# Feed-forward with seven block products in place of eight, a ring of PSUM banks, and the down product in four groups

**Profile.** How to read it: one execution, slowest core, us unless ns; L and a number is a source line. 1 busy time by engine, 2 the same in 40 slices (tenths; PEclk the granted TensorE clock), 3 DMA queues, 4 the chain that set the end, 5 groups by cost and what they waited for, 6 DMA issues and landing times.

```text
span 2530.0 us, 28475 instructions
## 1 busy us (share of the span) xinstructions
PE 2314.6 (91%) x9936; PEld 1844.6 (73%) x9936; DVE 1233.3 (49%) x1567; ACT 1209.3 (48%) x1955; POOL 784.7 (31%) x599
## 2 busy tenths in 40 slices
PE   4777888888888887899999999999999999999999
PEld 3655666666666665688888888888888888888887
DVE  6889998999889982315115115115115115114112
ACT  5878888888888973323223223223223223222221
POOL 4334444444445533231231221231230230330220
PEclk9887999999999998899999999999999999999999
DMA  3010111111112114323232232222223223223211
GB/s 100 17 31 20 38 59 51 51 51 54 59 51 70 42 42 139 111 84 90 64 92 84 63 92 83 72 83 85 83 71 92 76 71 96 72 71 96 70 48 59
DMA packets 166326, 175.97 MB, mean 70 GB/s; under 512 B 13616, under 2 KB 103728, under 8 KB 166192
## 3 DMA queue, kind: packets, MB, share of 16 engines
q1 hardware_dynamic: 166192, 174.12, 22.4%
HBM read 140.52 MB, written 33.55 MB: 69 GB/s over the span
## 4 chain that ended last, share of the span: by engine, by line
PE 59%; DVE 0%; ACT 0%; DMA 0%; issue 0%; SPq 0%; ACTq 0%
PE gate_ps L1218 6%; PE up_ps L1220 6%; PE gate_ps L1220 6%; PE up_ps L1218 6%; PE up_ps L1219 6%; PE gate_ps L1219 6%; PE down_ps L1247 6%; PE down_ps L1249 6%; PE down_ps L1248 6%; PE turn_ps L1211 1%; DMA xt<-x 0%; DVE xt L1364 0%; DVE xT_lo L1371 0%; DVE bn L1354 0%; DVE mv L1358 0%
## 5 line engine op out<-in xcount | busy, mean ns | idle before, releaser
L1181 POOL TENSOR_TENSOR w_lo<-w_in,w_hi 128x512 fp32r<-128x512 f32 x176 | 224.2, 1296 | 1101.6 <-ACT w_hi L1277 1101.6
L1381 DVE TENSOR_TENSOR hid<-up_ps,gated 128x512 f32<-128x512 f32 x176 | 121.8, 692 | 823.6 <-PE up_ps L1220 822.7
L1299 ACT ACTIVATE gated<-gate_ps 128x512 f32<-128x512 f32 x176 | 105.2, 598 | 667.3 <-PE gate_ps L1220 667.2
L346 PE MATMUL acc_ps<-mix_hi,w_hi 128*128 128x512 f32 x768 | 322.3, 420 | 88.2 <-DVE G L797 43.2
L275 POOL TENSOR_TENSOR mix_lo<-mixed,mix_hi 128x512 fp32r<-128x512 f32 x192 | 275.5, 1444 | 396.3 <-ACT mix_hi L482 396.3
L348 PE MATMUL acc_ps<-mix_hi,w_lo 128*128 128x512 f32 x768 | 313.5, 408 | 0.0
L347 PE MATMUL acc_ps<-mix_lo,w_hi 128*128 128x512 f32 x768 | 313.3, 408 | 0.0
L1218 PE MATMUL gate_ps<-xT_hi,w_hi 128*128 128x512 f32 x704 | 278.8, 396 | 2.8 <-DVE xT_lo L1371 2.8
L1247 PE MATMUL down_ps<-w_hi,hid_hi 128*128 128x512 f32 x704 | 279.7, 397 | 0.0
L1220 PE MATMUL gate_ps<-xT_hi,w_lo 128*128 128x512 f32 x704 | 278.5, 396 | 0.0
L1219 PE MATMUL gate_ps<-xT_lo,w_hi 128*128 128x512 f32 x704 | 278.5, 396 | 0.0
(11 more groups left out here) (126 smaller groups left out, 4092.1 us busy)
## 6 DMA issues: line engine op xcount, KB each, us to landing
w_in<-w SPq DMA_DIRECT2D x264, 256.0 KB, 3.4
xres<-x SPq DMA_DIRECT2D x112, 256.0 KB, 2.9
xin<-x SPq DMA_DIRECT2D x64, 256.0 KB, 2.8
xt<-x SPq DMA_DIRECT2D x32, 512.0 KB, 4.2
out<-xout SPq DMA_DIRECT2D x64, 256.0 KB, 3.2
x<-xout SPq DMA_DIRECT2D x48, 256.0 KB, 2.0
vv<-x SPq DMA_DIRECT2D x16, 256.0 KB, 2.9
x<-xin SPq DMA_DIRECT2D x16, 256.0 KB, 2.0
```

What stands on the lines that cost most here:

```text
L346: pe.matmul(acc_ps[:, g, :], hi, mix_hi[:, c, :], start=(c == 0), stop=False)
L1181: g_.tensor_tensor(w13_lo[:, f % R, n], w13_in[:, f % 2, n], w13_hi[:, f % R, n].bitcast(F32), ALU.subtract).then_inc(w13_low, 1)
```

**Starting point.**

- time of the profiled execution: 2531.75 us
- its span: 2530.0 us
- TensorE matmul busy: 2314.6 us (91%), 9936 instructions
- VectorE busy: 1233.3 us (49%)
- ScalarE busy: 1209.3 us (48%)
- GpSimd busy: 784.7 us (31%)
- chain that ended last: TensorE 59%
- mean granted TensorE clock: 0.973

**Reference program.**

```python
x = L0_attn_x                                  # 4 x 2048 x 512, float32
x = x + time_mixing(layernorm(x), ...)         # not touched by the change
x = x + ffn(layernorm(x), w1, w3, w2)

def ffn(inputs, w1, w3, w2):                   # 8 experts, 512 -> 1408 -> 512
    x = inputs.reshape(B, E, C, D)             # expert e has 256 tokens of each batch: 1024 in all
    gate = einsum('becd,edf->becf', x, w1)
    up = einsum('becd,edf->becf', x, w3)
    h = silu(gate) * up
    return einsum('becf,efd->becd', h, w2).reshape(B, T, D)
```

**Change tried.** Gate and up of a chunk are one product of blocks: the tokens in two halves, the contraction of 512 in two halves, and w1 and w3 side by side. The change computes it by seven block products of half the contraction, on four sums of weight blocks (GpSimd, a chunk ahead, in a tile of their own) and four sums of token blocks (VectorE, once per expert). The seven results are put together by additions on VectorE. All PSUM outputs of TensorE (products, transposes, down sums) take turns in a ring of six banks; two more banks hold the hidden values. The down product runs in four groups of chunks within the expert (after chunks 3, 6, 8 and 10), and VectorE adds each group's eight tiles to an accumulator in SBUF. The loop over the experts is written out. The diff, cut to its core; functions that it removes stand in the section above.

```diff
 def feed_forward(nc, sem, x2, w1, w3, w2, out, B, S):
...
-    NH = N // T
-    R = 3
-    LN_AT = (0, 1, 3, 4)
+    H = C // 2
+    RING, W2RING = 4, 3
+    NF = E * FC
+    PG1X11, PG2X21, PU2T4, PS1T1, PS3T3, PS4X22, PS2T2 = range(7)
+    ORDER = (PG1X11, PG2X21, PS4X22, PS2T2, PS3T3, PU2T4, PS1T1)
+    BANKS = 6
+    AFTER = {3: (0, 1, 2), 6: (3, 4, 5), 8: (6, 7), 10: (8, 9, 10)}
+    LATE = (3, 6)
+    TURNS = {2: (0, 1), 3: (2, 3), 6: (4, 5), 7: (6, 7)}
+    GROUPS = list(AFTER.values())
+    def units():
+        for n in range(NT):
+            yield "turn", 0, n
+        for e in range(E):
+            for f in range(FC):
+                for j in ORDER:
+                    yield "product", e * FC + f, j
+                    if e + 1 < E and j == PS3T3:
+                        for n in TURNS.get(f, ()):
+                            yield "turn", e + 1, n
+                if f in AFTER:
+                    for n in range(NT):
+                        yield "down", (e, GROUPS.index(AFTER[f])), n
...
-        w13_in = sb("w13_in", [P, 2, 2, C, P])
-        w13_hi = sb("w13_hi", [P, R, 2, C, P], F32R)
-        w13_lo = sb("w13_lo", [P, R, 2, C, P], F32R)
+        w13_in = sb("w13_in", [P, 2, 4, H, P])
+        w13_sum = sb("w13_sum", [P, 4, H, P])
+        w13_hi = sb("w13_hi", [P, 2, 7, H, P], F32R)
+        w13_lo = sb("w13_lo", [P, 2, 7, H, P], F32R)
...
+        xf = sb("xf", [P, 7, H, T])
+        x_hi = sb("x_hi", [P, 7, H, T], F32R)
+        x_lo = sb("x_lo", [P, 7, H, T], F32R)
+        first = sb("first", [P, T])
+        base = sb("base", [P, T])
+        gated = sb("gated2", [P, T])
+        up = sb("up", [P, 2, T])
+        hid_hi = sb("hid_hi", [P, RING, 2, T], F32R)
+        hid_lo = sb("hid_lo", [P, RING, 2, T], F32R)
+        acc = sb("acc", [P, NT, D])
+        ring_ps = [psum(f"ring_ps{n}", [P, T]) for n in range(BANKS)]
+        hid_ps = [psum(f"hid_ps{n}", [P, T]) for n in range(2)]
...
+            def weight_sums(k):
+                if not exists(k):
+                    return
+                w, s = w13_in[:, k % 2], w13_sum
+                pool.wait_ge(w13_loaded[k % 2], 64 * (k // 2 + 1))
+                if k > 0:
+                    pool.wait_ge(s31_low, k)
+                g_.tensor_tensor(s[:, 1], w[:, 1], w[:, 0], ALU.subtract).then_inc(s3_made, 1)
+                g_.tensor_tensor(s[:, 0], w[:, 0], w[:, 3], ALU.add).then_inc(s1_made, 1)
+                pool.wait_ge(s3_made, k + 1)
+                g_.tensor_tensor(s[:, 3], w[:, 3], s[:, 1], ALU.subtract).then_inc(s2_made, 1)
+                pool.wait_ge(s2_made, k + 1)
+                g_.tensor_tensor(s[:, 2], w[:, 2], s[:, 3], ALU.subtract).then_inc(s4_made, 1)
+            def weights_low(k):
+                if not exists(k):
+                    return
+                w, hi, lo = w13_in[:, k % 2], w13_hi[:, k % 2], w13_lo[:, k % 2]
+                pool.wait_ge(w_high, k + 1)
+                g_.tensor_tensor(lo[:, 0:3], w[:, 1:4], hi[:, 0:3].bitcast(F32), ALU.subtract).then_inc(w_low, 1)
+                pool.wait_ge(s_high, k + 1)
+                g_.tensor_tensor(lo[:, 5:7], w13_sum[:, 2:4], hi[:, 5:7].bitcast(F32), ALU.subtract).then_inc(s42_low, 1)
+                g_.tensor_tensor(lo[:, 3:5], w13_sum[:, 0:2], hi[:, 3:5].bitcast(F32), ALU.subtract).then_inc(s31_low, 1)
...
+            for e in range(E):
                 for f in range(FC):
+                    k = e * FC + f
+                    for late in LATE:
+                        if f == late + 1:
+                            low_w2(k - 1)
+                    if f == FC - 1:
+                        low_w2(k)
+                    weights_low(k + 1)
+                    if f == FC - 1 and e + 1 < E:
+                        for j in LOW_POOL[:2]:
+                            tokens_low(e + 1, j)
+                    weight_sums(k + 2)
+                    if f == FC - 1 and e + 1 < E:
+                        for j in LOW_POOL[2:]:
+                            tokens_low(e + 1, j)
+                    if f not in LATE and f < FC - 1:
+                        low_w2(k)
...
+            def free_bank(unit):
+                n = PLACE[unit] - BANKS
+                if n < 0:
+                    return
...
+            def multiply(k, j):
+                e, f = divmod(k, FC)
+                if f == 0:
+                    if j in LOW_DVE:
+                        pe.wait_ge(x_low_dve, len(LOW_DVE) * e + LOW_DVE.index(j) + 1)
+                    else:
+                        pe.wait_ge(x_low_pool, len(LOW_POOL) * e + LOW_POOL.index(j) + 1)
+                pe.wait_ge(w_low if j in (PG1X11, PG2X21, PU2T4) else s42_low if j in (PS4X22, PS2T2) else s31_low, k + 1)
+                free_bank(("product", k, j))
+                for c in range(H):
+                    hi, lo = w13_hi[:, k % 2, j, c], w13_lo[:, k % 2, j, c]
+                    pe.matmul(bank(k, j)[:], hi, x_hi[:, j, c], start=(c == 0), stop=False)
+                    pe.matmul(bank(k, j)[:], hi, x_lo[:, j, c], start=False, stop=False)
+                    mm = pe.matmul(bank(k, j)[:], lo, x_hi[:, j, c], start=False, stop=(c == H - 1))
+                mm.then_inc(product, 1)
...
+            def down(e, g, tiles, part):
+                group = GROUPS[g]
+                for n in tiles:
+                    if part[0] == group[0]:
+                        free_bank(("down", (e, g), n))
+                    half, cols = n // (NT // 2), slice(n % (NT // 2) * P, (n % (NT // 2) + 1) * P)
+                    for f in part:
+                        k = e * FC + f
+                        pe.wait_ge((hid_low1, hid_low2)[half], k + 1)
+                        pe.wait_ge(w2_low, k + 1)
+                        hi, lo = hid_hi[:, k % RING, half, cols], hid_lo[:, k % RING, half, cols]
+                        pe.matmul(down_bank(e, g, n)[:], hi, w2_hi[:, k % W2RING, :], start=(f == group[0]), stop=False)
+                        pe.matmul(down_bank(e, g, n)[:], hi, w2_lo[:, k % W2RING, :], start=False, stop=False)
+                        mm = pe.matmul(down_bank(e, g, n)[:], lo, w2_hi[:, k % W2RING, :], start=False,
+                                       stop=(f == group[-1]))
+                    if part[-1] == group[-1]:
+                        mm.then_inc(down_summed, 1)
+            pe.wait_ge(id_made, 1)
+            for n in range(NT):
+                turn(0, n)
+            for e in range(E):
                 for f in range(FC):
+                    k = e * FC + f
+                    for j in ORDER:
+                        multiply(k, j)
+                        if e + 1 < E and j == PS3T3:
+                            for n in TURNS.get(f, ()):
+                                turn(e + 1, n)
+                    if f in AFTER:
+                        g = GROUPS.index(AFTER[f])
+                        if f in AFTER[f]:
+                            down(e, g, range(4), AFTER[f][:-1])
+                            down(e, g, range(4), AFTER[f][-1:])
+                            down(e, g, range(4, NT), AFTER[f])
+                        else:
+                            down(e, g, range(NT), AFTER[f])
...
+            def weights_high(k):
+                if not exists(k):
+                    return
+                act.wait_ge(w13_loaded[k % 2], 64 * (k // 2 + 1))
+                if k >= 2:
+                    act.wait_ge(product, summed(k - 2, PU2T4))
+                f_(w13_hi[:, k % 2, 0:3], w13_in[:, k % 2, 1:4], ACT.Copy).then_inc(w_high, 1)
+            def high_s(k):
+                if not exists(k):
+                    return
+                act.wait_ge(s4_made, k + 1)
+                if k >= 2:
+                    act.wait_ge(product, summed(k - 2, PS1T1))
+                f_(w13_hi[:, k % 2, 3:7], w13_sum[:], ACT.Copy).then_inc(s_high, 1)
...
+            def tokens_high(e, j):
+                if j in (PG1X11, PG2X21, PS4X22):
+                    act.wait_ge(xf_made, (e + 1) * NT)
+                else:
+                    act.wait_ge({PS2T2: t2_made, PS3T3: t3_made, PS1T1: t1_made, PU2T4: t4_made}[j], e + 1)
+                if e > 0:
+                    act.wait_ge(product, summed(e * FC - 1, j))
+                f_(x_hi[:, j], xf[:, j], ACT.Copy).then_inc(x_high, 1)
+            def copy_first(k):
+                act.wait_ge(product, summed(k, PG1X11))
+                if k > 0:
+                    act.wait_ge(up1_made, k)
+                    act.wait_ge(up2_made, k)
+                f_(first[:], bank(k, PG1X11)[:], ACT.Copy).then_inc(first_copied, 1)
+            def silu(k, half):
+                act.wait_ge((gate1_made, gate2_made)[half], k + 1)
+                f_(hid_ps[half][:], hid_ps[half][:], ACT.Silu).then_inc((silu1_made, silu2_made)[half], 1)
+            def hidden_high(k, half):
+                act.wait_ge((hid1_made, hid2_made)[half], k + 1)
+                if k >= RING:
+                    act.wait_ge(down_summed, down_done(k - RING))
...
```

(248 more changed lines are left out.)

340 lines of the change are left out of this document (125 added, 215 removed).

**Forecast.** The prediction took TensorE to bound the feed-forward. From 2531 us it subtracted 123 for removed matmuls and added 25 for waits inside experts and 5 for the start, giving 2438 us, range 2408 to 2500.

**After the run.** Faster: a run takes 3.7% less time than it did.

| | before | after |
|---|---|---|
| time, median of 4 runs each | 2531.91 us (2530.27 to 2534.12) | 2438.63 us (2434.27 to 2440.37) |
| span of the profiled execution | 2530.0 us | 2438.6 us |
| last matmul of the time mixing ends at | 1006.7 us | 1008.2 us |
| from there to the first product of the feed-forward | 18.1 us | 33.2 us |
| from there to the first product of the second chunk | 36.0 us | 48.8 us |

The ratio of the times is 0.963, with a 95% interval of 0.9618 to 0.9642. The lower rows of the table are counted in the timelines of TensorE.

A forecast was written before the change was run, and what follows sets the result against it.

The forecast's parts named there:

- the added work keeps up: Per feed-forward chunk, VectorE needs 9 us, GpSimd 8.4 and ScalarE about 6, all fitting within TensorE's 9.8 us, two barely.
- the slack that the forecast named: Four times an expert, the down product gives the other engines 5.6 us for each of its chunks to catch up.
- The way to a slower kernel that was named: Feed-forward loop GpSimd, ScalarE, GpSimd, after VectorE's chain, takes 12 us a chunk, not 9.8; about 2550 us; slower 0.07.
- The term for waits inside the experts: 2 us of waiting at each expert's third and fourth chunk, 1 to 2 us at its end: about 25 us.
- The term for the start: Feed-forward start grows by some 5 us: eight token tiles, their four sums and the casts precede the first products.
- the main term: In the feed-forward's products, 528 matmuls fewer on TensorE at 0.233 us each, 123 us off the path setting the end.

**Why the prediction came out where it did, and which of its terms were off.**

**The main cause is as forecast: 528 matmuls fewer on an engine that had no gap.** Before, TensorE was busy 1170 of 1170 us in the long stretch of the feed-forward, at 0.233 us a matmul; the seven products take 42 matmuls a chunk in place of 48, and 528 x 0.233 is 123 us. With 528 matmuls put back, and nothing else undone, the kernel took 2548.25 us, 109.6 us more than the changed kernel and 15.7 us more than the kernel before; an expert in the middle then takes 187.7 us beside 187.2 before and 174.2 after the change. The 13.6 us between 109.6 and 123.2 are losses of the changed kernel that the longer chunks hide: some 12 us at the transposes and 1.4 us at the start. Writing out the loop over the experts, alone, gave 2533.66 us beside 2532.52: nothing.

**That the added work keeps up held, but the room that the forecast gave it is missing in three chunks of an expert.** The forecast gave VectorE 9 us a chunk and GpSimd 8.4 against TensorE's 9.8. With a third of the products' matmuls left out, so that TensorE no longer set the pace everywhere, VectorE took 8.96 us for a chunk with neither the table load nor sums of tokens, and GpSimd 8.65. But VectorE took 11.1 us for each of the two chunks of an expert with the table load and the normalization, and 10.6 us for the tenth, where it also makes two sums of the next expert's tokens. So in three of the seven chunks that no down product follows, VectorE takes more than TensorE's 9.8 us. That this costs TensorE so little in the changed kernel fits the slack that the forecast named, the chunks with a down product, in which the others catch up. No wait of TensorE in the changed kernel is for weights or a bank. The way to a slower kernel that was named, a loop of GpSimd's sums, ScalarE's cast and GpSimd's low parts that takes 12 us in each chunk, is not there. The run with a third left out gave 158 us, where the matmuls left out are 287 us: TensorE's waits grew by 89 us, 32 of them for GpSimd's low parts of weights, and its granted clock was 0.98 in the mean in place of 1.00, some 24 us by estimate.

**The term for waits inside the experts, 25 us, was too large and in the wrong place.** The forecast put it at the third and fourth chunk, where table loads delay the weights' copies, and at each expert's end. None of TensorE's waits is for those copies, and none comes at an expert's end. The table load delays the normalization of the next expert's tokens, and with it their transposes: one wait in the third and one in the seventh chunk of each of seven experts, 14 waits of 0.45 to 0.82 us, 7.4 us in all. With the transposes moved one product later the kernel took 2430.46 us, 8.2 us less, and the 14 waits were gone. What the experts lose in all is 17 us, as the sum below shows.

**The term for the start, 5 us, was too small by some 9 us.** The first product comes 33.2 us after the time mixing where it came after 18.1, and the second chunk begins after 48.8 us where it began after 36.0; since a chunk now has six matmuls fewer, 1.4 us, that is 12.8 + 1.4 = 14.2 us lost. The forecast named the reason, eight token tiles, four sums and the casts ahead of the first product, but gave the 5 us without adding up their durations, and it left out two things. VectorE and GpSimd slowed each other: three of four low parts on VectorE took 3.4 us each beside GpSimd's, and 1.22 us with GpSimd held back until they were done. That alone gained nothing (2438.95 us beside 2438.63). And more than one chain ends at nearly the same point: with GpSimd held back, with the low parts of the token blocks that need no sum made first, and with one product of the first chunk run twice, the second chunk began after 49.1, 49.8 and 49.0 us. In the first two of these TensorE waited 3.0 us there for GpSimd's low parts of the second chunk's weights. In the changed kernel itself these were ready only 1.15 us before they were needed (1055.85 and 1057.00 us). So the start is not set by VectorE's sums alone. Which share of the 14.2 us each chain would give up if both were shortened wasn't tried.

**The sum was right to 1 us by luck, because two errors met; that it came near is owed to the main term.** Between the two profiled spans 91.4 us went. The removed matmuls give 123.2; the start takes back 14.2; the transposes with the gaps around them take 1.7 us more in each of seven experts (5.8 us where it was 4.1), 12 in all; what else is missing in each of the seven, 15.4 - 13.0 - 1.7 = 0.7 us, takes 5; the time mixing ended 1.5 us later. That leaves 90.5 of the 91.4. The forecast took back 25 + 5 = 30 us; measured were 12 + 5 inside the experts and 14 at the start. What the 5 us inside the experts are was not traced.

**What to carry to other kernels.**

Where one engine has no gap, work that is taken from it is worth nearly its full duration (here 109.6 of 123 us came back when it was put back), and work added to others costs little as long as each keeps up with that engine; count the slowest repeat (here the chunk with the table load, 11.1 us) and where the slack is that makes up for it, not the typical one. A start is a race of several chains: shortening one shows nothing while another ends at the same time, so look there for the time at which the steady pace begins, not for the first instruction. A short wait at a fixed place in every repeat can be cured by moving the waiting instruction one step later in its engine's order: here that gave 8.2 us for one line in two places.

**What the runs showed of the hardware.**

Operations of VectorE with both inputs in SBUF slow down while GpSimd works, and those with one input in PSUM don't: at the start 128x1024 elements took 1.22 us alone, 2.2 to 2.3 us beside GpSimd's low parts of weights and 3.4 us beside its low parts of tokens, while the 128x512 sums with an input in PSUM took 0.69 us in both kernels, though GpSimd's busy share of the long stretch went from 21% (247 of 1170 us) to 59% (629 of 1070 us). The Trainium skill, GPSIMD Engine Reference, section Specifications, says that GpSimd shares its SBUF interfaces with VectorE, with contention for instructions that have two SBUF inputs; the trace agrees, with up to 2.8 times the duration (3.40 us in place of 1.22) as its price.

In these rows the two engines took turns, and the one that began first all but kept its time. Each of VectorE's three slowed low parts ended 1.08 us behind the GpSimd operation that it had met (1043.53 and 1044.61 us, 1046.85 and 1047.93, 1050.17 and 1051.25), and GpSimd's three took 2.52, 3.35 and 3.35 us, where they took 2.4 us each in the run that held them back until VectorE had finished. Inside the experts GpSimd can be the one that loses: a sum of VectorE at 1196.33 us kept its 1.22 us, and GpSimd's 128x512 operation that began 0.07 us behind it took 2.30 us where 1.30 is usual.

A table load took 1.28 us and nothing more: the logarithm starts 0.01 us behind its end (1305.76 us behind 1304.47 + 1.28). The Trainium skill, ScalarE: Activation LUTs, section What ACT_TABLE_LOAD costs, gives about 1283 ns for the load, which the trace shows, and about 1380 ns of draining for every switch of sets, which this trace doesn't show around its table loads; the measurement decides.

At the start of the changed kernel TensorE's granted clock fell twice. It was 0.50, the lower level of 1.2 GHz, from 1015 to 1030 us, after the engine had stood still from 1008.2 us on; its transposes ran at that level from 1020.0 us. It was back at 1.00 from 1033 to 1036 us, and then 0.50 again, in and behind a second standstill from 1032.6 to 1041.4 us, the wait for the first low parts of tokens:

```profile
1033.00:1036.00 3.00, 0.00 (x0) 0.00 (x0) 2.71 (x2) 3.00 (x5) 1.75 (x2) 1.00 0.98 340
...
1040.00:1045.00 5.00, 3.26 (x7) 2.15 (x8) 5.00 (x4) 3.52 (x5) 3.98 (x2) 0.50 0.05 19
```

So the first products went at a pitch of 0.43 us a matmul; full clock was back by 1050 us. In the kernel before the clock was 0.50 from 1015 to 1025 us too, and its first matmuls of products went at 0.43 us as well.

Later, the changed kernel's waits of 0.45 to 0.82 us left the clock at 1.00. With a third of the products' matmuls left out it fell where TensorE stood still for 3.8 us (1068.2 to 1072.0 us), and the matmuls behind that went at 0.43 us until 1077.6 us, where 0.233 is the pitch at full clock.
